# A state-space layer and a linear-attention layer: the depthwise convolution packed in columns of TensorE, and a rearranged head

## The diff under test

A matmul of the new convolution takes 32 channels with their four taps on 128 partitions, and writes 32 output columns; four of them cover the 128 channels. SP copies the rows of xin, shifted by 0 to 3 steps, into a tile `taps` by 16 transfers for each block. The weights are 32 columns wide and are built by one VectorE operation. The slots of the convolutions, of the first two Z, of XN and of the FiLM product are moved; the FiLM weights come in two loads into one place. In the head, the last convolution block of the first group is done in two halves, the first of which has an own PSUM bank, and the first two B states are broadcast by TensorE from xd. Some semaphores are merged.

```diff
-    ("CV", 1, 1, [0, 0, 1, 2]),
+    ("CV", 1, 1, [5, 5]),
...
-    ("CV", 2, 1, [11, 11, 11, 14]),
+    ("CV", 2, 1, [20, 20]),
...
-    ("CV", 3, 1, [28, 28, 29, 29]),
+    ("CV", 3, 1, [34, 34]),
...
-    ("CV", 0, 2, [53, 53, 54, 54]),
...
+    ("CV", 0, 2, [59, 59]),
...
-    (58, [("Z", 0, 1), ("CV", 0, 2)]),
+    (60, [("Z", 0, 1), ("CV", 0, 2)]),
...
-    ("FM", 0, 0, [28, 30, 32, 36, 38, 41, 43, 45]),
-    ("FT", 1, 0, [50]),
+    ("FM", 0, 0, [28, 28, 29, 29, 38, 39, 40, 41]),
+    ("FT", 1, 0, [46]),
...
+        ("XN", 0, 2, [23]),
+        ("XN", 1, 2, [35]),
         ("XP", 0, 1, [39, 41, 42, 44]),
         ("DT", 0, 1, [49]),
-        ("XN", 0, 2, [52]),
-        ("XN", 1, 2, [52]),
-        ("XI", 0, 2, [62, 62, 63, 63]),
+        ("XI", 0, 2, [58, 58, 59, 59]),
+        ("Z", 0, 1, [60, 61, 62, 63]),
...
+B_FIRST_AT, XI_HALF_AT = 50, 22
 HEAD = [
     ("XI", 1, 1, [0, 0, 0, 0]),
-    ("Z", 0, 0, [0, 0, 0, 0]),
-    ("CV", 0, 1, [0, 0, 0, 0]),
+    ("CV", 0, 1, [12, 12]),
 ]
-HEAD_SLOTS = {("Z", 1, 0): [9, 10, 11, 12], ("CV", 1, 1): [9, 10, 11, 12], ("CV", 2, 1): [15, 15, 16, 16]}
-HEAD_BURSTS = [(6, [("Z", 0, 0), ("CV", 0, 1)]), (14, [("Z", 1, 0), ("CV", 1, 1)])]
+HEAD_SLOTS = {("Z", 1, 0): [9, 10, 11, 12], ("CV", 1, 1): [15, 15]}
+HEAD_BURSTS = [(6, [("Z", 0, 0)]), (16, [("Z", 1, 0), ("CV", 0, 1), ("CV", 1, 1)])]
...
+        def shift(sp, own, j):
+            row = 2 * GB * (TAPS - 1 + P) - TAPS + 1
+            sp_wait(sp, xin_done, own * 4 + (j + 1))
+            sp_wait(sp, filled["CV"], own * 4 + j)
+            rows = xin[j % 2][:, :, :, :].rearrange("p e b t -> p (e b t)")
+            for c in range(P // TR):
+                for t in range(TAPS):
+                    sp.dma_start(taps[TR * t:TR * (t + 1), c, :, :, :].rearrange("h e b t -> h (e b t)")[:, 0:row],
+                                 rows[TR * c:TR * (c + 1), t:t + row]).then_inc(taps_in, 16)
...
             elif kind == "CV":
                 if part == 0:
-                    wait(pe, xin_done, own * 4 + (j + 1))
-                e = 2 * j + half
-                for t in two:
-                    last = pe.matmul(out[:, half * GT:(half + 1) * GT].rearrange("p (b t) -> p b t", b=GB),
-                                     W["conv"][:, e, t, :], xin[j % 2][:, half, :, t:t + P], start=(t == 0), stop=(t == TAPS - 1))
+                    wait(pe, taps_in, 16 * 4 * TAPS * ((own - 1) * 4 + (j + 1)))
+                for c in range(P // TR):
+                    last = pe.matmul(out[TR * c:TR * (c + 1), part * GT:(part + 1) * GT].rearrange("p (b t) -> p b t", b=GB),
+                                     W["conv"][:, 2 * j + part, c, :], taps[:, c, part, :, 0:P], start=True, stop=True)
...
+        def first_b():
+            pe.wait_ge(xd_done, 1)
+            for n in range(2):
+                last = pe.matmul(dA[:, 2, n, :], C["ident"][0:XD, RANK + n:RANK + n + 1].broadcast_to([XD, P]), xd[0:XD, :], start=True, stop=True)
+            last.then_inc(half_rows_then_b, 1)
...
+        def last_conv(j):
+            wait(dve, u_done, j - 1)
+            for e in range(2):
+                if e == 0:
+                    dve.wait_ge(half_rows_then_b, 2)
+                else:
+                    dve.wait_ge(xin_done, j + 1)
+                for t in range(TAPS):
+                    last = tap(j, t, e, (2 * j + e) * (TAPS - 1) + t)
+            last.then_inc(filled["CV"], 1)
...
-            if p < 8 and p % 2 == 0:
+            if g == 0 and p < 2:
+                gps.wait_ge(*((half_rows_then_b, 4), (b_loaded[0], 16))[p])
+            elif p < 8 and p % 2 == 0:
```

More of the change, by code:

```diff
@@ L189, in mamba @@
     xin = [sb(f"xin{i}", [P, 2, GB, TAPS - 1 + P]) for i in range(2)]
+    taps = sb("taps", [P, P // TR, 2, GB, TAPS - 1 + P])
     u = [sb(f"u{i}", [P, KI, GT]) for i in range(2)]
@@ L222, in mamba @@
         sem(n) for n in ("init_done", "dA_ready", "dbu_ready", "scan_done", "hcD_done", "hcP_done", "yD_done", "yP_done"))
-    bn_done, stats_done, lnv_done, rstd_done, neg_done, nmr_done, xhat_done = (
-        sem(n) for n in ("bn_done", "stats_done", "lnv_done", "rstd_done", "neg_done", "nmr_done", "xhat_done"))
+    bn_done, stats_done, lnv_neg_done, rstd_done, nmr_done, xhat_done = (
+        sem(n) for n in ("bn_done", "stats_done", "lnv_neg_done", "rstd_done", "nmr_done", "xhat_done"))
     filled = {k: sem("filled_" + k) for k in PARTS if k not in ("XN", "FT")}
@@ L232, in mamba @@
         sem(n) for n in ("xin_done", "u_done", "xd_done", "dt_done", "zs_done", "og_done"))
-    tap_done = sem("tap_done")
-    abs_done, exp_done, log_done = (sem(n) for n in ("abs_done", "exp_done", "log_done"))
+    half_rows_then_b = sem("half_rows_then_b")
+    tap_done, taps_in, film_half = (sem(n) for n in ("tap_done", "taps_in", "film_half"))
+    soft_step = sem("soft_step")
     du_done, dtc_done, uD_done, dmm_done, yz_done, yt_done, yzf_done = (
@@ L268, in bursts_at @@
         listed = HEAD_BURSTS + BURSTS[1:] if at == 0 else BURSTS
-        return [(q, [(*key, (side_base[at] + keys.index(key)) % BANKS) for key in items if key in keys]) for q, items in listed]
+        first = [("Z", 0, 0, (side_base[-1] + [entry[:3] for entry in side_at(-1)].index(("Z", 0, 1))) % BANKS)]
+        return [(q, (first if at == 0 and q == HEAD_BURSTS[0][0] else []) +
+                 [(*key, (side_base[at] + keys.index(key)) % BANKS) for key in items if key in keys]) for q, items in listed if at >= 0]
     FIRST = -2
@@ L306, in load_b @@
             sp_wait(sp, dbu_ready, g * PAIRS - 8 + 2 * (k + 1))
-            sp.dma_start(bc[:, 0, 4 * k:4 * k + 4, :], io["b"][4 * k:4 * k + 4, :].partition_broadcast(P)).then_inc(b_loaded[k], 16)
+            n = 2 if g == 0 and k == 0 else 4 * k
+            sp.dma_start(bc[:, 0, n:4 * k + 4, :], io["b"][n:4 * k + 4, :].partition_broadcast(P)).then_inc(b_loaded[k], 16)
         def load_c(sp, g, k):
@@ L319, in keep @@
             sp.dma_start(io["o"][bass.ds(gq * GB + b, 1), :, :].rearrange("b t d -> (b t) d"), oS[b][:, :]).then_inc(o_stored[b], 16)
+        def shift(sp, own, j):
[7 more added lines that the diff above has]
+                                 rows[TR * c:TR * (c + 1), t:t + row]).then_inc(taps_in, 16)
         def body(g, at):
             ge, gp, gq = g + 2, g + 1, g - 1
+            if at == 0:
+                shift(sp, 1, 1)
+                sp_wait(sp, gate_v, 1)
+                for n in range(4):
+                    sp.dma_start(io["gate"][:, n * P:(n + 1) * P], oS[1][TR * n:TR * n + NB, 0:P]).then_inc(gate_out, 16)
+                sp.dma_start(W["out"][:, :, :], io["outT"].rearrange("(k p) n -> p k n", p=P)).then_inc(out_in, 16)
             if at == -2:
@@ L353, in body @@
                 load_group(sp, io, o_in, g_in, x0, 0, edge["first_in"])
-            if inside(at, 0):
+            if at > 0 and inside(at, 0):
                 load_c(sp, g, 3)
+            if at >= 0 and inside(at, 1):
+                shift(sp, gp, 2)
             if inside(at, -1):
-                for b in range(GB):
-                    keep(sp, gq, b)
+                keep(sp, gq, 0)
+            if at >= 0 and inside(at, 1):
+                shift(sp, gp, 3)
+            if at == NG - 1:
+                sp_wait(sp, film_half, 1)
+                sp.dma_start(W["in"][:, :, 0:DI], film_v4[:, 4:8, :]).then_inc(film_in, 16)
+            if inside(at, -1):
+                keep(sp, gq, 1)
             if inside(at, 1):
@@ L367, in body @@
                 load_b(sp, gp, 1)
+                if at >= 0 and inside(at, 2):
+                    shift(sp, ge, 0)
                 load_c(sp, gp, 0)
@@ L371, in body @@
                 load_b(sp, gp, 3)
+                if at >= 0 and inside(at, 2):
+                    shift(sp, ge, 1)
                 load_c(sp, gp, 2)
-                if at == -1:
-                    sp.dma_start(W["out"][:, :, :], io["outT"].rearrange("(k p) n -> p k n", p=P)).then_inc(out_in, 16)
             if at == -1:
-                sp_wait(sp, gate_v, 1)
-                for n in range(4):
-                    sp.dma_start(io["gate"][:, n * P:(n + 1) * P], oS[1][TR * n:TR * n + NB, 0:P]).then_inc(gate_out, 16)
+                load_c(sp, 0, 3)
+                shift(sp, 1, 0)
         over_groups(body)
@@ L428, in piece @@
             if kind == "FM":
-                if part == 0:
-                    pe.wait_ge(film_in, 32)
-                chunk = W["in"][:, part - 4, 0:DI] if part >= 4 else W["conv"][:, 2 * part:2 * part + 2, :, :].rearrange("p e t c -> p (e t c)")
+                if part % 4 == 0:
+                    pe.wait_ge(film_in, 16 * (part // 4 + 1))
+                chunk = W["in"][:, part % 4, 0:DI]
                 for n in range(4):
@@ L434, in piece @@
                                      start=(part == 0), stop=(part == KC - 1))
+                if part == 3:
+                    last.then_inc(film_half, 1)
             elif kind == "FT":
@@ L460, in piece @@
                 e = 2 * j + half
```

(68 more changed lines are left out.)

31 lines of the change are left out of this document (15 added, 16 removed).

## The program it belongs to

```python
xn = _layernorm(x, ln_g, ln_b) * (1.0 + scale[:, None, :]) + shift[:, None, :]   # shift, scale, gate from cond
x_in, z = split(einsum('bsd,ed->bse', xn, in_proj_w), 2)        # 1024 channels each
u = silu(depthwise_conv(x_in, conv_w, taps=4, causal) + conv_b)
dt_r, B, C = split(einsum('bsd,ed->bse', u, x_proj_w), [64, 80])  # 16 states
dt = softplus(einsum('bsr,dr->bsd', dt_r, dt_proj_w) + dt_proj_b)
h = h * exp(dt_t * A) + (dt_t * u_t) * B_t                       # for every t, channel and state
y = sum_n(h * C_t) + u * D_param
x = x + gate * einsum('bsd,ed->bse', y * silu(z), out_proj_w)
# then: layernorm, q, k, v, linear attention over 16 heads, layernorm with FiLM, silu, product, residual
```

## Where the time went without the edit

| | before |
|---|---|
| time, median of 3 runs | 668.97 us (665.28 to 677.85) |
| profiled execution: its own time, span of its slowest core | 667.31 us, 665.8 us |
| PE, DVE, ACT, POOL busy in the span | 579.7, 547.6, 437.7, 486.5 us |
| PE convolution L469, 192 matmuls | 51.8 us busy, mean 416 ns |
| POOL products dbu L886, 128 | 299.3 us busy, mean 2367 ns |
| POOL readouts hS L897, 56 | 132.6 us busy, mean 2367 ns |
| first POOL product starts, last POOL readout | 59.88 us, 510.90 to 513.24 us |
| POOL busy in 60 to 160, 160 to 265, 265 to 370, 370 to 475 us | 86.23, 99.43, 104.57, 103.50 us |
| PE granted clock in the same four stretches | 0.79, 0.93, 0.98, 0.75 |

### Its profile

One profiled execution on the slowest core, in us unless ns is written; L12 is line 12 of the kernel. 1 busy time (PEld: TensorE's weight loads), 2 busy tenths in 40 slices (PEclk: granted clock), 3 DMA queues, 4 the chain that ended last, 5 costly groups with the idle time before them and its releaser, 6 DMA issues. The chain is left out here.

```text
span 665.8 us, 11087 instructions; the slowest of 8 cores (656.1 to 665.8 us)
## 1 busy us (share of the span) xinstructions
PE 579.7 (87%) x3088; PEld 466.8 (70%) x3088; DVE 547.6 (82%) x671; ACT 437.7 (66%) x969; POOL 486.5 (73%) x227
## 2 busy tenths in 40 slices
PE   2797999798999996999998767989878697999997
PEld 0476888687887765887767656666546386888986
DVE  5282578989898999999989999997898488898764
ACT  1136677888777889779688778685763344383744
POOL 0004978699989989999999999999897274144133
PEclk9996888688889999999999776868778779999999
DMA  8885700001430000330000149100073264423011
GB/s 242 255 255 153 262 1 2 0 2 57 138 94 17 1 16 1 98 126 33 17 15 3 33 141 294 57 1 17 0 229 119 64 171 130 124 76 93 1 64 64
DMA packets 25854, 57.70 MB, mean 87 GB/s; under 512 B 4065, under 2 KB 6529, under 8 KB 25794
## 3 DMA queue, kind: packets, MB, share of 16 engines
q1 hardware_dynamic: 25506, 56.82, 27.8%
q10 hardware_dynamic: 288, 0.18, 0.1%
HBM read 50.55 MB, written 6.44 MB: 86 GB/s over the span
## 5 line engine op out<-in xcount | busy, mean ns | idle before, releaser
L886 POOL TENSOR_TENSOR dbu<-du,bc 128x1024 f32<-128x1024 f32 x128 | 299.3, 2367 | 72.6 <-DMA bc<-b_scratch 58.6
L559 ACT ACTIVATE dA<-dt,c_small 128x256 f32<-128x256 f32 x512 | 212.1, 462 | 62.2 <-DVE hC L746 59.4
L829 DVE TENSOR_TENSOR_SCAN dA<-dA,dbu 128x512 f32<-128x512 f32 x144 | 169.1, 1212 | 4.6 <-ACT dA L559 4.6
L829 DVE TENSOR_TENSOR_SCAN hS<-dA,dbu 128x512 f32<-128x512 f32 x112 | 130.3, 1205 | 18.2 <-ACT dA L559 16.4
L897 POOL TENSOR_TENSOR hS<-hS,bc 128x1024 f32<-128x1024 f32 x56 | 132.6, 2367 | 12.5 <-DVE hS L829 12.5
L389 PE MATMUL Y<-c_ident,hC 128*128 128x128 f32 x576 | 85.8, 305 | 17.0 <-DVE hC L746 17.0
L746 DVE TENSOR_TENSOR hC<-dA,bc 128x1024 f32<-128x1024 f32 x72 | 88.2, 1224 | 14.4 <-DVE dA L829 13.5
L389 PEld LDWEIGHTS Y<-c_ident,hC 128*128 128x128 f32 x576 | 75.9, 158 | 27.7 <-issue 25.9
L462 PE MATMUL side<-sh_tile,sh_weights 128*128 128x256 f32 x256 | 68.3, 424 | 7.4 <-PEq L1816 3.6
L389 PE MATMUL Y<-c_ident,hS 128*128 128x128 f32 x448 | 67.2, 304 | 7.2 <-POOL hS L897 7.2
L443 PE MATMUL side<-sh_weights,sh_tile 128*128 128x256 f32 x256 | 70.0, 421 | 0.0
(11 more groups left out here) (188 smaller groups left out, 808.3 us busy)
## 6 DMA issues: line engine op xcount, KB each, us to landing
bc<-b_scratch SPq DMA_DIRECT2D x32, 512.0 KB, 4.0
ada<-in_adaT SPq DMA_DIRECT2D x8, 512.0 KB, 11.3
sh_tile<-in_x SPq DMA_DIRECT2D x7, 512.0 KB, 9.6
sh_weights<-in_inT SPq DMA_DIRECT2D x6, 512.0 KB, 10.0
c_out_w<-in_outT SPq DMA_DIRECT2D x1, 2048.0 KB, 21.0
o_scratch<-oS SPq DMA_DIRECT2D x8, 256.0 KB, 2.0
c_conv_w<-in_filmW SPq DMA_DIRECT2D x1, 2048.0 KB, 12.6
sh_weights<-in_filmW SPq DMA_DIRECT2D x1, 2048.0 KB, 18.5
```

The source lines that it names most:

```text
L559: last = act.activation(dA[:, q % A_RING, e, :], dt[j % 2][:, e, :], ACT.Exp, scale=C["A"][:, 2 * j + e, n:n + 1])
L829: dve.tensor_tensor_scan(out.rearrange("p e t -> p (e t)"), dA[:, q % A_RING, :, :].rearrange("p e t -> p (e t)"), dbu[(q // 2) % B_RING][ ...
L886: gps.tensor_tensor(dbu[p % B_RING][:, :, :, :], du[j % 2][:, :, :].unsqueeze(1).broadcast_to([P, 2, 2, GT]), bc[:, 0, n:n + 2, :].unsquee ...
```

## Timing with the edit

The edit cost 1.9% of the run time.

The changed kernel took 683.03 us (median of 6 runs, 680.86 to 702.06) against 670.56 us (median of 6, 665.28 to 677.85) on the same chip: ratio 1.0188, 95% interval 1.0115 to 1.0262. A second series, on another chip, gave 1.0263 (1.0186 to 1.0340). Medians and ranges are over all runs; the ratios leave out slow runs, in which as a rule the cores of one die stood at a lower granted clock. The kernel is slower, by about 2% (the interval leaves open whether by more), where a time of 655 us was forecast.

A forecast was written before the change was run, and what follows sets the result against it. GpSimd was taken to bound the kernel; 1.7 us from the start, about 10 from head idle time and about 3 from later waits summed to 15 us, some 1 us given back: 655 us, between 647 and 667 us.

The forecast's parts named there:

- GpSimd bounds the kernel: From first product to last readout: GpSimd work 431.9 us of 453.4 us, so only about 21.5 us idle can be won.
- The packed convolution goes from 16 matmuls to 8: In each of 12 convolutions: 8 matmuls with 32 output columns save about 3.3 us, some 39 us of TensorE.
- Nearly all of that is off the path: After 160 us GpSimd sets the pace, so nearly all of TensorE's some 39 us saving is off the path.
- In the head the step sizes of block 1 come about 8 us earlier: In the head: reordering ends the first two du waits and wins about 10 of 13.8 us of idle time.
- The strongest way to the other side: Head and later shifts: about 9 us issue each stalls TensorE and ScalarE, 20 us lost, about 684 us; slower chance 0.06.
- The likeliest case: Whole kernel: faster by over 2%, chance 0.50, with 655 us predicted.
- The last block in halves: At the start: the last convolution block in halves brings du forward by about 1.7 us.
- The stage after GpSimd's last readout hardly moves: After 513 us: the stage should hardly move.

## Afterwards

### Why the prediction was wrong

The main cause of the measured outcome is the second shift of the head. A shift is the 16 transfers that copy the shifted rows for one block of the convolution; the head is the way from the first to the fourth du of the first group (du is the product dt * u, with which GpSimd's work on a block can begin). The second shift can be issued only after the convolution ahead of it has read the one tile of shifted rows, its transfers take SP about 10 us, and the convolution that needs them stands three slots, some 5 us, further on. TensorE stood for 10.0 us, and for 7.1 us at the third shift, ScalarE and GpSimd behind it. From the du of block 1 to that of block 2 it took 46.2 us instead of 33.5 us, and the head as a whole became 9.2 us longer where it should have become some 10 us shorter. With a quarter of the transfers in the shifts of the head and the first group the same stretch took 36.5 us instead of 48.5 us on one chip (further matmuls in TensorE's gap in both kernels), the head 94.8 us instead of 106.3 us, and the kernel 676.56 us instead of 690.10 us. With the convolution put back to full matmuls without any shift, the stretch took 32.8 us.

- *GpSimd bounds the kernel, and only its idle time can be won, 21.5 us of it.* Right in kind: its work stayed 431 us, the stage behind it 152 us, and the slowdown is 17.2 us of further idle time on GpSimd in the profiled execution. The 21.5 us was too small: the waits that were read add up to 26.5 us, as neighbouring instructions overlap and the sum of the busy times counts that twice.
- *The packed convolution goes from 16 matmuls to 8 and saves some 39 us of TensorE.* The saving came out, the way to it did not: busy time fell by 35.4 us (51.8 to 16.4 us), but the count stayed at 16 for each block (192 in all). The row of 8 matmuls that gave the price had taken 1.08 us; 16 of the new ones took 1.07 us at the higher clock. Half the count and twice the price cancelled, which was luck. The Trainium skill, TensorEngine Tiling (Array Packing), "Overview", gives up to four times for a small dimension of at most 32; by these busy times it is a factor of 3.2 here.
- *Nearly all of that is off the path.* Half right. It won nothing, as said, but it was not free. In the second and third groups, where the convolution of block 3 had kept TensorE busy, a gap opened, the granted clock fell from 1.00 to 0.50 (2.4 to 1.2 GHz), and ScalarE waited 1.1 us for the convolution behind the gap and 2.7 us for the gate projection. Twice the stretch became 3.2 to 3.3 us longer (24.7 and 25.1 us before). The Trainium skill, TensorE: Matmul & The Clock Gate, "Part 1: The HAM clock gate", has the clock throttled by default and released by activity; the trace agrees at this gap. Matmuls put into the gap kept the clock at 1.00 in the second group and left 25.7 us there on every core, against 27.2 us without them on that chip; in the third group they helped where the clock was 1.00 and hurt where it was 0.81. The clock is not the whole cause: at 1.00 about 1 us of the loss stayed, with the convolution now right ahead of the gate projection and ScalarE waiting 1.37 us for that, and two cores that stood at 0.81 without any fall took 27.0 us.
- *In the head the step sizes of block 1 come about 8 us earlier, the first two waits for du go, and 10 of 13.8 us of idle time are won.* This is the step that failed: the sum counted what the new order wins and put the wait for the second shift, priced only in a rival, at nothing. The step sizes came 5.8 us earlier (76.87 instead of 82.66 us), the first wait fell from 4.32 to 0.41 us, and the way to the du of block 1 became 4.1 us shorter. The second wait stayed (4.13 us), and ahead of it came 17.4 us of waits on late decays and scans, where 3.7 us had been: 12.7 us lost from block 1 to block 2, and 9.2 us lost in the head instead of 10 us won. Even with a quarter of the transfers the head was 2 us longer than before the change; TensorE still waited up to 6.1 us for a shift there, and no run shows what the new order is worth without any such wait.
- *The strongest way to the other side: a shift takes about 9 us to issue, the second one in the head waits for a convolution three slots ahead of its reader; if TensorE stands there and at the later shifts too, 684 us.* The mechanism in the head and the size of the issue (10.0 to 11.2 us) came true; the weight was wrong. It had a chance of 0.06 although both of its numbers, 9 us of issue and 5 us of room, stood in the text and already gave a stall. The likeliest case should have held it. That its time came so near (683.03 us) is in part luck: the later shifts, which it counted, were harmless (with quarter transfers there the middle changed by less than 1 us), and about half of the loss has causes that it did not name.
- *The last block in halves gives 1.7 us at the start.* Not borne out: the first du came 0.6 us earlier (medians of the cores), while the cores of one run differ by some 4 us there.
- *The stage after GpSimd's last readout hardly moves.* Right, but the group before it lost 3.6 us. Its FiLM weights now come in two loads into one place, and TensorE waited 5.7 us for the second on the slowest core (2.2 to 5.7 us on all), with ScalarE waiting behind it. The trace shows that wait; no run took it away. The clock plays into it: in the run with further matmuls and quarter shifts one core at 1.00 took 25.4 us there, as before, although TensorE waited 2.8 us.

The three losses, 9.2, 5.5 and 3.6 us, less 0.6 us at the start, add up to 17.7 us; the medians of the last du lie 16.8 us apart.

### What to carry to other kernels

A transfer that must be issued between two uses of one buffer needs its whole chain as room: the last reader, the issue of all its parts, the landing. Put that sum against the distance between the two uses first, in the head above all, where work is bunched. And a saving on an engine that is not the bottleneck is not always harmless: look at what the freed stretch does to TensorE's clock just ahead of a product that others wait for.

### What the runs showed of the hardware

Sixteen small transfers (65 KB each, SBUF to SBUF, 32 rows) occupied SP's queue for 10.0 to 11.2 us on the slowest core, a median of 591 ns each, while each landed in about 2.0 us: for such a row the issue, and not the landing, sets when the last one is there. The Trainium skill, DMA: Bandwidth & Descriptors, "Anatomy of one DMA", has completion latency and not setup dominate the fixed cost of a single transfer on GpSimd's path; these transfers are SP's, and for a row of 16 on one queue the measurement is the other way round.

The granted clock also stood at 0.81, between its two levels. With the further matmuls in the gap one core had 0.81 over six stretches of 4 us in a row in the third group, with TensorE busy for 22.9 of the 24 us, while another core of the same run showed 1.00 in all six with 21.5 us. From block 2 to block 3 of that group two cores of one die had 1.00, and the two others of that die 0.78 on average. On the 8 cores of that run it went with the outcome of the further matmuls without exception: 25.7 us at 1.00, 29.8 to 30.6 us at a mean of 0.78 to 0.81.
